# A transformer block on one core: inputs of the feed-forward and its projection weights transposed by DMA transfers instead of by TensorE

### What does this kernel compute?

```python
def _layernorm(x, axis=-1, eps=1e-05):
    m = jnp.mean(x, axis=axis, keepdims=True)
    v = jnp.var(x, axis=axis, keepdims=True)
    return (x - m) / jnp.sqrt(v + eps)
...
def ternary_quant(w_fp32, g=GROUP_SIZE):          # GROUP_SIZE = 64
    w = w_fp32.astype(jnp.bfloat16)
    w_g = w.reshape(-1, g)
    scale = jnp.clip(jnp.mean(jnp.abs(w_g), axis=-1, keepdims=True), 1e-08, None)
    q = jnp.clip(jnp.round(w_g / scale), -1, 1)
    w_hat = (q * scale).reshape(w.shape)
    return w + jax.lax.stop_gradient(w_hat - w)
...
wq_gu = ternary_quant(w_gate_up)                  # (4096, 512)
gu = jnp.einsum('bsd,hd->bsh', x, wq_gu)
gate, up = jnp.split(gu, 2, axis=-1)
h = jax.nn.silu(gate) * up
hn = rms_norm(h)
wq_p = ternary_quant(w_proj)                      # (512, 2048)
return jnp.einsum('bsh,dh->bsd', hn, wq_p)
...
h = _L0_tok_ref(x, ...)
h = h + _L0_attn_ref(_layernorm(h, axis=-1), ...)
h = h + _L0_ffn_ref(_layernorm(h, axis=-1), ...)
```

### What does the change do?

The f32 transposes of the inputs of blocks 1 to 3 by TensorE go away. ScalarE and VectorE split each normalised tile as it lies, tokens in partitions, into `x16_hi` and `x16_lo` (two buffers each), and two DMA transfers with a transpose, issued by SyncE, bring them into `x2_hi` and `x2_lo`. Block 0 keeps the old way. The eight weight tiles `q_val` are likewise transposed by a DMA transfer straight into `w_proj_t`; TensorE's transposes and ScalarE's copies of them go away. SyncE now issues weight loads, transposing transfers and stores in one fixed order. `diag` and `inv` share the memory of `sq_sum`, and two semaphores serve the loads of `w2` in place of eight.

```diff
--- before.py
+++ after.py
@@ -162,7 +162,7 @@
         emb_tr, emb_done = sem("emb_tr"), sem("emb_done")
         b1_tr, b1_ready = sem("b1_tr"), sem("b1_ready")
         w2_first = [sem(f"w2_first{m}") for m in range(KD)]
-        w2_in = [sem(f"w2_in{c}") for c in range(CB)]
+        w2_in = [sem(f"w2_in{i}") for i in range(2)]
         warm = sem("warm")
         b2_in = [sem(f"b2_in{i}") for i in range(2)]
         hid_done, gelu_done = sem("hid_done"), sem("gelu_done")
...
@@ -1134,8 +1134,7 @@
         hn_hi = sb("hn_hi", [P, JF, TW], F16)
         hn_lo = sb("hn_lo", [P, JF, TW], F16)
         y = wo_raw[:, 2:4]
-        diag = sb("diag", [P, TB, T])
-        inv = sb("inv", [P, TW])
+        inv = sq_sum[:, NBLK % 2]
         q_raw = sb("qp_raw", [P, 2, 2 * D])
         q_abs = sb("qp_abs", [P, 2 * D], BF16)
         q_sign = sb("qp_sign", [P, 2 * D], BF16)
@@ -1143,6 +1142,8 @@
         q_scale = sb("qp_scale", [P, G], BF16)
         q_diff = sb("qp_diff", [P, 2 * D], BF16)
         q_val = sb("qp_val", [P, 2 * D], BF16)
+        x16_hi = sb("x16_hi", [P, 2, D], F16)
+        x16_lo = sb("x16_lo", [P, 2, D], F16)
         onesq = sb("onesq", [P, P])
         ms = sb("ms", [P, TB])
         rms = sb("rms", [P, TB])
@@ -1150,7 +1151,6 @@
         ps_gate = ps("ps_gate", [P, 2, TW])
         ps_up = ps("ps_up", [P, 2, TW])
         ps_x = ps("ps_x", [P, KD, T])
-        ps_q = ps_x[:].rearrange("p k t -> p (k t)").bitcast(BF16).rearrange("p (n t) -> p n t", t=P)
         ps_sum = ps("ps_sum", [P, TW])
         ps_y = ps("ps_y", [P, 2, D])
 
@@ -1169,7 +1169,9 @@
             sem("qp_abs_done"), sem("qp_sign_done"), sem("qp_sum_done"), sem("qp_scale_done"), sem("qp_full_done"))
         q_diff_done, q_val_done, q_keep_done, q_kept, q_out_done = (
             sem("qp_diff_done"), sem("qp_val_done"), sem("qp_keep_done"), sem("qp_kept"), sem("qp_out_done"))
-        q_tr, q_stored = sem("qp_tr"), sem("qp_stored")
+        q_tr = sem("qp_tr")
+        x16hi_done, x16lo_done = sem("x16hi_done"), sem("x16lo_done")
+        x2_in = [sem(f"x2_in{i}") for i in range(2)]
 
         def groups(t):
             return t[:].rearrange("p (g w) -> p g w", w=GROUP)
@@ -1177,7 +1179,7 @@
         QTILES = JF // 2
         STARTS = (0, 2, 5, 7, 10, 13, JF + 2, JF + 8)
         EARLY = 6
-        NORM, TURN, SPLIT = 9, 10, 11
+        NORM, SPLIT = 9, 10
 
         def tile_at(m, j, offset):
 
@@ -1190,12 +1192,8 @@
 
             return [j - first] if m == 0 and first <= j < first + TB else []
 
-        def transpose_bank(m, t):
-
-            if m == 1 and t in (1, 2):
-                return ps_y[:, t - 1].rearrange("p (k t) -> p k t", t=T)
-            bank = ps_sum[:] if m == 1 else [ps_gate[:, 0], ps_gate[:, 1], ps_up[:, 0], ps_up[:, 1]][t]
-            return bank.rearrange("p (k t) -> p k t", t=T)
+        def transpose_bank(t):
+            return [ps_gate[:, 0], ps_gate[:, 1], ps_up[:, 0], ps_up[:, 1]][t].rearrange("p (k t) -> p k t", t=T)
 
         def chunks(eng, m, step):
 
@@ -1219,13 +1217,45 @@
 
         @block.sync
         def _(sp):
-            sp.wait_ge(h_done, NB // 2)
-            for u in range(QTILES):
-                wait(sp, q_sign_done, u - 1)
-                sp.dma_start(q_raw[:, u % 2], w_proj[u // QF * P:(u // QF + 1) * P, u % QF * (2 * D):(u % QF + 1) * (2 * D)]).then_inc(q_in[u % 2], 16)
-            for n in range(NB):
+            def load_weights(u):
+                if u < QTILES:
+                    wait(sp, q_sign_done, u - 1)
+                    sp.dma_start(q_raw[:, u % 2], w_proj[u // QF * P:(u // QF + 1) * P,
+                                                         u % QF * (2 * D):(u % QF + 1) * (2 * D)]).then_inc(q_in[u % 2], 16)
+
+            def transpose_weights(u):
+                sp.wait_ge(q_out_done, u + 1)
+                a, f = u // QF, u % QF
+                sp.dma_start_transpose(w_proj_t[:, f * QT:(f + 1) * QT, a * P:(a + 1) * P], q_val[:]).then_inc(q_tr, 16)
+
+            def transpose_x(m, t):
+                n = (m - 1) * TB + t
+                sp.wait_ge(x16hi_done, n + 1)
+                wait(sp, up_mm, (m - 1) * JF)
+                sp.dma_start_transpose(x2_hi[:, m % 2, :, t * T:(t + 1) * T], x16_hi[:, t % 2]).then_inc(x2_in[t % 2], 16)
+                sp.wait_ge(x16lo_done, n + 1)
+                sp.dma_start_transpose(x2_lo[:, m % 2, :, t * T:(t + 1) * T], x16_lo[:, t % 2]).then_inc(x2_in[t % 2], 16)
+
+            def store(n):
                 sp.wait_ge(y_done, n + 1)
                 sp.dma_start(out[n], y[:, n % 2]).then_inc(y_out[n % 2], 16)
+
+            sp.wait_ge(h_done, NB // 2)
+            load_weights(0)
+            load_weights(1)
+            for m in range(2):
+                for j in range(JF):
+                    for u in tile_at(m, j, (2, 4)):
+                        transpose_weights(u)
+                        load_weights(u + 2)
+                    for t in block_at(m, j, SPLIT):
+                        transpose_x(1, t)
+            for m in (1, 2):
+                for t in range(TB):
+                    transpose_x(m + 1, t)
+                    store((m - 1) * TB + t)
+            for n in range(2 * TB, NB):
+                store(n)
             for s in y_out:
                 sp.wait_ge(s, 16 * NB // 2)
 
@@ -1234,7 +1264,7 @@
             nc.gpsimd.memset(onesq[:], 1.0).then_inc(onesq_done, 1)
             for m in range(NBLK):
                 acc = sq_sum[:, m % 2]
-                wait(pool, sum_mm, m - 1)
+                wait(pool, inv_mm, m - 1)
                 pool.wait_ge(sq_done, m * JF + 2)
                 nc.gpsimd.tensor_tensor(acc, sq[:, 0], sq[:, 1], ALU.add).then_inc(acc_done, 2)
 
@@ -1249,17 +1279,14 @@
 
         @block.scalar
         def _(act):
+            def round_first_x(t):
+                act.wait_ge(x2_mm, t + 1)
+                nc.scalar.copy(x2_hi[:, 0, :, t * T:(t + 1) * T], transpose_bank(t)).then_inc(x2hi_done, 1)
+
             def round_x(m, t):
-                u = m * TB + t
-                act.wait_ge(x2_mm, u + 1)
-                wait(act, up_mm, (m - 1) * JF)
-                nc.scalar.copy(x2_hi[:, m % 2, :, t * T:(t + 1) * T], transpose_bank(m, t)).then_inc(x2hi_done, 1)
-
-            def store_proj(u):
-
-                act.wait_ge(q_tr, u + 1)
-                a, f = u // QF, u % QF
-                nc.scalar.copy(w_proj_t[:, bass.ds(f * QT, QT), bass.ds(a * P, P)], ps_q).then_inc(q_stored, 1)
+                act.wait_ge(xn2_done, m * TB + t + 1)
+                wait(act, x2_in[t % 2], 32 * (((m - 1) * TB + t) // 2))
+                nc.scalar.copy(x16_hi[:, t % 2], xn2[:, xn_buffer(m, t)]).then_inc(x16hi_done, 1)
 
             def round_hn(m, j, b):
                 u = m * JF + j
@@ -1274,12 +1301,12 @@
                 act.wait_ge(ms_done, m + 1)
                 nc.scalar.activation(rms[:], ms[:], ACT.Sqrt).then_inc(rms_done, 1)
 
-            round_x(0, 0)
+            round_first_x(0)
             last["store_scale"](NB - 1)
             for half in range(2):
                 last["round_output"](NB - 1, half)
             for t in range(1, TB):
-                round_x(0, t)
+                round_first_x(t)
             last["output_deviations"](4, NB, 2)
             for m in range(NBLK):
                 def chunk(j, b):
@@ -1294,8 +1321,6 @@
                             act.wait_ge(q_in[u_q % 2], 16 * (u_q // 2 + 1))
                             wait(act, q_keep_done, u_q)
                             nc.scalar.activation(q_abs[:], q_raw[:, u_q % 2], ACT.Abs).then_inc(q_abs_done, 1)
-                        for u_q in tile_at(m, j, (4, 7)):
-                            store_proj(u_q)
                         for u_q in tile_at(m, j, (1, 1)):
                             act.wait_ge(q_scale_done, u_q + 1)
                             wait(act, q_kept, u_q)
@@ -1316,7 +1341,7 @@
                     if 0 < m < NBLK - 1:
                         round_x(m + 1, t)
             act.wait_ge(inv_mm, NBLK)
-            nc.scalar.copy(inv[:], ps_sum[:]).then_inc(inv_kept, 1)
+            nc.scalar.copy(inv, ps_sum[:]).then_inc(inv_kept, 1)
             with act.Fori(0, JF // 2) as j2:
                 for b in range(2):
                     round_hn(NBLK - 1, j2 * 2 + b, b)
@@ -1325,22 +1350,28 @@
         def _(dve):
             def norm(m, t):
                 n = m * TB + t
-                wait(dve, x2_mm, n - 3 if m <= 1 else n - 1)
+                if m == 1:
+                    dve.wait_ge(x2_mm, TB)
+                elif m > 1:
+                    dve.wait_ge(x16lo_done, n - TB - 1)
                 nc.vector.tensor_scalar(xn2[:, xn_buffer(m, t)], h[:, n], h_mean[:, n, 0:1], h_rstd[:, n:n + 1],
                                         ALU.subtract, ALU.mult).then_inc(xn2_done, 1)
 
+            def split_first_x(t):
+                dve.wait_ge(x2hi_done, t + 1)
```

(79 more changed lines are left out.)

### What does the profiler show before the change?

How to read it: one execution, slowest core, us unless ns; L and a number is a source line. 1 busy time by engine, 2 the same in 40 slices (tenths; PEclk the granted TensorE clock), 3 DMA queues, 4 the chain that set the end, 5 groups by cost and what they waited for, 6 DMA issues and landing times.

```text
span 740.6 us, 13551 instructions
## 1 busy us (share of the span) xinstructions
PE 705.0 (95%) x4667; PEld 380.4 (51%) x4677; DVE 504.4 (68%) x928; ACT 374.2 (51%) x537; POOL 151.7 (20%) x146
## 2 busy tenths in 40 slices
PE   8999999987999999999898899999999999999997
PEld 4444444664666666666554444444544454444443
DVE  1867778787899788888777886983255532554751
ACT  4666667424536435353555675662166612665310
POOL 6000000271121221212103332441024300333000
PEclk9999999998999999999999999999999999999999
DMA  8589886260000001000001100000000000000011
GB/s 254 164 248 278 237 259 190 95 190 2 1 2 2 2 1 57 0 0 1 1 2 57 58 30 28 1 1 14 30 14 0 0 29 29 0 0 0 1 57 57
DMA packets 25768, 44.24 MB, mean 60 GB/s; under 512 B 5216, under 2 KB 7040, under 8 KB 25728
## 3 DMA queue, kind: packets, MB, share of 16 engines
q1 hardware_dynamic: 24448, 39.52, 17.4%
q0 software_dynamic: 1280, 4.20, 2.0%
HBM read 31.12 MB, written 12.58 MB: 59 GB/s over the span
## 4 chain that ended last, share of the span: by engine, by line
PE 76%; DVE 12%; ACT 5%; issue 4%; DMA 2%; SPq 1%; POOL 0%; DVEq 0%; ACTq 0%; POOLq 0%
PE p_row L483 14%; PE ps_gate L1571 13%; PE ps_up L1571 12%; PE ps_y L1493 7%; PE ps_x L979 7%; PE ps_den L1069 6%; PE ps_up L1501 2%; PE ps_y L1501 2%; PE ps_gate L1501 2%; PE ps_den L1047 2%; DVE rden L838 1%; DVE r_sin L793 1%; DMA h<-in_L_ffn_w_gate_up_dram 1%; PE p_q L492 1%; DVE negmax L820 1%
## 5 line engine op out<-in xcount | busy, mean ns | idle before, releaser
L483 PE MATMUL p_row<-h,act_t 128*128 128x512 f32 x256 | 114.9, 596 | 0.1
L1244 POOL TENSOR_TENSOR wqkv_raw<-wqkv_raw 128x512 f32<-128x512 f32 x56 | 76.1, 1358 | 126.7 <-ACT wqkv_raw L1310 126.7
L1571 PE MATMUL ps_gate<-x_hi,w_gu_t 128*128 128x512 f16 x256 | 98.0, 383 | 1.1 <-DVE x_lo L1336 1.1
L1571 PE MATMUL ps_gate<-x_lo,w_gu_t 128*128 128x512 f16 x256 | 97.8, 382 | 0.0
L1571 PE MATMUL ps_up<-x_lo,w_gu_t 128*128 128x512 f16 x256 | 97.0, 379 | 0.0
L1571 PE MATMUL ps_up<-x_hi,w_gu_t 128*128 128x512 f16 x256 | 97.0, 379 | 0.0
L1428 DVE TENSOR_TENSOR hid<-ps_up,wqkv_raw 128x512 f32<-128x512 f32 (+1 forms) x64 | 44.2, 690 | 67.8 <-ACT wqkv_raw L1289 34.6
L483 PEld LDWEIGHTS p_row<-h,act_t 128*128 128x128 f32 x256 | 46.8, 190 | 51.5 <-issue 50.5
L1310 ACT ACTIVATE wqkv_raw<-hid 128x512 f32<-128x512 f32 (+1 forms) x64 | 40.3, 630 | 40.3 <-DVE hid L1428 39.9
L692 ACT COPY scale<-ps_den 128x512 f32<-128x512 f32 x15 | 8.8, 586 | 92.8 <-PE ps_den L1059 92.8
L1271 ACT CAST hn_hi<-hn_f 128x512 f32 (+1 forms) x64 | 39.3, 616 | 25.7 <-DVE hn_f L1343 22.0
(11 more groups left out here) (207 smaller groups left out, 1386.4 us busy)
## 6 DMA issues: line engine op xcount, KB each, us to landing
h<-in_L_ffn_w_gate_up_dram SPq DMA_DIRECT2D x16, 512.0 KB, 7.1
token_table<-h SPq DMA_DIRECT2D x32, 256.0 KB, 4.1
h<-in_L_tok_W_dram SPq DMA_DIRECT2D x7, 1024.0 KB, 8.1
qp_raw<-in_L_ffn_w_proj_dram SPq DMA_DIRECT2D x8, 512.0 KB, 3.7
out_dram<-wo_raw SPq DMA_DIRECT2D x16, 256.0 KB, 2.0
b_bc<-in_L_tok_b_dram SPq DMA_DIRECT2D x8, 256.0 KB, 6.0
h<-in_L_tok_W_dram SPq DMA_DIRECT2D x4, 256.0 KB, 3.9
wqkv_raw<-in_L_attn_Wq_dram SPq DMA_DIRECT2D x1, 1024.0 KB, 7.2
```

Source lines behind the costliest of these rows:

```text
L483: last = nc.tensor.matmul(p_row[:, j % 2], act_t[:, c % 2, m, j * P:(j + 1) * P], w2[:, c % 2, m], start=(m == 0), stop=(m == KD - 1))
L1244: nc.gpsimd.tensor_tensor(acc, acc, sq[:, b], ALU.add).then_inc(acc_done, 1)
L1571: last = nc.tensor.matmul(bank[:, b], w_gu_t[:, k, bass.ds(col, P)], x[:, m % 2, k], start=(k == 0 and x is x2_hi), stop=(k == KD - 1 and ...
```

### How long did it take before?

| | us |
|---|---|
| time, median of 3 runs (lowest to highest) | 747.31 (747.18 to 747.37) |
| the profiled execution's own time | 742.32 |
| its span in the trace | 740.6 |
| TensorE busy in the span | 705.0 (95%) |
| VectorE, ScalarE, GpSimd busy in the span | 504.4, 374.2, 151.7 |
| TensorE, VectorE, ScalarE busy from 400 to 450 us (block 0) | 46.5, 40.9, 33.9 |
| TensorE, VectorE, ScalarE busy from 590 to 625 us (projection of block 1, inputs of block 3) | 34.8, 11.7, 6.1 |

### What did the forecast say?

TensorE was taken to bound the feed-forward: 8.9 us of transposes plus 2.5 us of waits give 11.4 us at best, 735.9 us; about 1 us charged for transfers makes 737.0 us, range 731.5 to 752.0 us.

### What happened to the run time?

The kernel now needs 1.2% less time.

The changed kernel takes 735.98 us (median of 4 executions, 734.32 to 737.58) against 747.24 us (4 executions, 742.39 to 747.37): 11.3 us less. The ratio of the two kernels is 0.9879, 95% interval 0.9851 to 0.9907, which on 747.24 us is 9.0 us less (6.9 to 11.1).

The account below looks back on a forecast made before the run.

Parts of the forecast that it names:

- TensorE's queue: Feed-forward: eight groups of weight transposes and twelve of input transposes leave TensorE's queue, 3.5 + 5.4 = 8.9 us gained.
- Waits in block 0: TensorE's waits for a signed weight tile (4.4 us) and the last evicted tile (0.6 us) go; about half, 2.5 us, counted.
- charged 1 us for late transfers: 32 transposing transfers added on SyncE's queue cost about 1 us in all, moving 735.9 us to 737.0 us.
- Transfers of 2 to 3 us: Each transposing transfer on SyncE's queue assumed to take 2 to 3 us; plain ones land in 3.7 and 2.0 us.
- two tight places: A weight tile one chunk (3.5 us) behind another; the last input tile, issued 6.9 us before blocks 2 and 3.
- The other side: Transposing transfers take 8 us or more, landing late before blocks 2 and 3: about 757 us; chance of slower 0.26.

### Why was the prediction right, and where it missed?

**The forecast.** 737.0 us was forecast, 735.98 us measured, by way of 10.3 us expected to go. The feed-forward got 10.5 us shorter, between two traces; by the ratio of the whole executions it is 9.0 us (6.9 to 11.1).

**TensorE's queue was the gain: right.** The prediction counted 8.9 us of transposes taken off the engine that sets the end. A group of eight bf16 transposes of a weight tile held TensorE about 0.45 us, one of four f32 transposes of an input tile 0.44 us; by the timeline of the kernel before, 4.7 us of them lay in block 0 and block 1's first chunk, 0.9 us in the rest of block 1, and 1.7 and 2.0 us in the two projections, 9.3 us in all. The main cause of the measured outcome is that time. Done apart, the two halves gave it too: with only the inputs by DMA transfers the feed-forward was 6.4 us shorter, with only the weight tiles 3.7 us (3.6 us of queue; 0.6 us of waiting left at the first projection, and about as much came in block 0), together 10.1 of the 10.5 us. The two projections show it without any wait in the way: they got 1.7 and 2.0 us shorter, just what the transposes had taken there.

**Waits in block 0: size about right, the place wrong.** The prediction expected half of TensorE's 5.0 us of waits for weight tiles back as waits for VectorE's hidden product, and charged 1 us for late transfers, so 1.5 us net. Net it was the 1.2 us by which 10.5 exceeds 9.3: 0.6 us for the copy of the last weight tile ahead of the first projection, and 0.6 us in block 0. But the hidden product cost only 1.3 us; the large wait was one of 3.8 us ahead of block 1, for the low half of its last input tile, with 1.7 us of half-clock products behind it. That place was not among those the prediction named, and "about half" was a guess from VectorE being 82% busy, so that the net came out close was partly luck. Timelines of the changed kernel, VectorE and then SyncE, show how it comes about:

```profile
431.15 1.76 DVE L1419 TENSOR_TENSOR qp_diff<-qp_abs,qp_diff 128x1024 bf16<-128x1024 bf16 x1
432.83 0.53 DVE L1357 TENSOR_SCALAR wo_raw<-h,h_mean,h_rstd 128x512 f32<-128x512 f32 x1
...
435.81 1.50 DVE L1357 TENSOR_SCALAR wo_raw<-h,h_mean,h_rstd 128x512 f32<-128x512 f32 x1
...
438.43 1.20 DVE L1406 TENSOR_REDUCE qp_sum<-qp_abs 128x16 f32<-128x1024 bf16 x1
439.67 0.88 DVE L1409 TENSOR_SCALAR qp_scale<-qp_sum 128x16 bf16<-128x16 f32 x1
440.46 0.68 DVE L1368 TENSOR_TENSOR x_lo<-wo_raw,x_hi 128x512 f16<-128x512 f32 x1
```

```profile
435.92 1.23 SPq L1229 DMA_TRANSPOSE w_proj_t<-qp_val  x1
437.19 0.58 SPq L1223 DMA_DIRECT2D qp_raw<-in_L_ffn_w_proj_dram  x1
437.81 1.20 SPq L1235 DMA_TRANSPOSE x_hi<-x_hi  x1
439.05 1.27 SPq L1237 DMA_TRANSPOSE x_lo<-x_lo  x1
440.37 1.27 SPq L1235 DMA_TRANSPOSE x_hi<-x_hi  x1
441.68 1.27 SPq L1237 DMA_TRANSPOSE x_lo<-x_lo  x1
```

TensorE ended block 0 at 440.5 us. VectorE had the last low half ready at 441.1 us, though its step belongs to chunk 13 of 16: it was two chunks behind. SyncE issued the transfer at 441.7 us, having just issued the high half, at 1.3 us each. It landed some 2.6 us later, and TensorE went on at 444.3 us. So of the wait 1.2 us pass before the issue and some 2.6 us are the flight. The 1.2 us are not VectorE's last step alone: SyncE had been busy without a pause since 435.92 us, when VectorE had just signed a weight tile whose transfer comes first in SyncE's fixed order, and could not have issued the last low half before 441.64 us however early it was ready. With the second buffer, and with less work for VectorE, the same 5.8 us lie between the starts of these two transfers, and what changed was when the first could go. Both VectorE's lateness and that order stand behind the wait; no run changed the order.

**With VectorE's work in block 0 as it is, the waits move and do not leave: shown.** In the changed kernel and five more that kept VectorE's work there, or nearly, TensorE waited for something that hung on VectorE, at one place or another. With the weight tiles alone by DMA it was 4.2 us for a normalised tile. With the inputs alone it was 4.4 us for signed weight tiles. With block 1's input split two chunks earlier it was 2.7 us for the sum of squares and 1.9 us within block 0 (1.4 us for VectorE's hidden product, 0.5 us for ScalarE's SiLU), and the feed-forward took 351.1 us, against 351.2 us with the change as made. With a second buffer for the finished weight tile, so that VectorE did not wait for transfers, it was 3.8 us ahead of block 1 again, and 350.8 us. With that buffer and the earlier split together the wait for the sum was still 2.8 us, and the feed-forward took 350.6 us. Only taking work from VectorE (two of its steps for each weight tile over 64 of 1024 columns, which leaves part of the quantisation out) let TensorE run through block 0 without a wait, and took 5.3 us off: 345.9 us. VectorE still waited 4.1 us for transfers there. The 1.9 us left ahead of block 1 lie within the flight of the last transfer, issued at 434.0 us, before TensorE ended block 0 at 434.7 us, and landed 2.6 us later.

**Transfers of 2 to 3 us, and their two tight places: right, and harmless.** The prediction gave a transposing transfer 2 to 3 us without a row of one; they took 2.5 us (128x512) and 3.1 us (128x1024). It named two places where they could be late: a weight tile that follows the one before by one chunk, and the last input tile ahead of blocks 2 and 3. VectorE did stand at two weight tiles, 2.1 us and 2.0 us, at such places. That cost almost nothing: with a second buffer, and so without those waits, the feed-forward was 0.4 us shorter. The last tile before block 3 was issued at 612.1 us and could land some 2.5 us later, 2 us ahead of the block's first product at 616.8 us; in the projections the whole queue time was gained, 1.7 and 2.0 us. The other side, slower with transfers of 8 us or more, did not come.

The Trainium skill, "VectorE: DVE Perf Modes", section "The three transpose paths", lists 1309 ns for one 128x128 bf16 transpose by DMA and 390 ns on TensorE. No transfer here has a single block. Four blocks landed together in 2.5 us and eight in 3.1 us, so four blocks more cost 0.6 us; on TensorE a bf16 block held the queue 0.45 / 8 = 0.06 us. Where a latency can be covered and TensorE is full, what counts is the queue time given up and not which of the two is the quicker path.

### What carries over to other kernels?

When an engine is full, moving a side task off it gives back that task's queue time, even to a path with several times the latency; check beforehand whether its waits are for an engine that is nearly full too, since those waits do not leave but move to the next place where the two meet. Where the last piece of a transfer chain feeds the next block, the flight comes on top of whatever its producer is late, and moving the steps or adding buffers does not help while the producer has more work than the stretch allows: take work from it. Look as well at what a queue with a fixed order issues ahead of that last piece; no run here had another order. Compare stretches of the traces as well as medians when executions of one kernel differ ahead of the change.

### What did the runs show of the hardware?

A transposing DMA holds SyncE 1.2 to 1.3 us at its issue (1.67 us at the most in the changed kernel), for 128x512 and 128x1024 alike, against 0.58 us for the plain 512 KB load beside it. Four in a row, as for the last two tiles of block 1's input, need 5 us of the queue alone.

Some of VectorE's steps with all operands in SBUF take longer when they start while a GpSimd addition runs. Normalising a tile took 0.53 us at 432.83 us and 1.50 us at 435.81 us, when a GpSimd addition ran from 435.31 us; the comparison of 128x1024 took 1.76 us at 442.99 us, beside one from 442.48 us, and 0.68 us at 421.59 us, beside none:

```profile
435.31 1.71 POOL L1274 TENSOR_TENSOR wqkv_raw<-wqkv_raw 128x512 f32<-128x512 f32 x1 [2.95 <-ACT wqkv_raw L1335]
439.25 1.27 POOL L1274 TENSOR_TENSOR wqkv_raw<-wqkv_raw 128x512 f32<-128x512 f32 x1 [2.23 <-ACT wqkv_raw L1335]
442.48 1.72 POOL L1274 TENSOR_TENSOR wqkv_raw<-wqkv_raw 128x512 f32<-128x512 f32 x1 [1.97 <-ACT wqkv_raw L1335]
```

Such a comparison ended 0.55 us behind the addition, so it seems to have waited for its end. A step that started first was not stretched: the product that signs a weight tile took 0.69 us from 435.20 us. A reduction took 1.22 us at 406.95 us, where an addition was running when it started, and 1.22 us at 414.10 us, beside none. The Trainium skill, "SBUF — State Buffer", section "Who interferes with whom", says that VectorE and GpSimd share a pair of SBUF ports, that a VectorE step with two SBUF inputs, or in a two-port mode, contends for it with a GpSimd step that reads SBUF, and that a reduction does not. The trace agrees in these rows. No run took GpSimd's additions away, so how much of VectorE's lateness is due to them stays open.

The executions start in two ways. The first eight products of `p_hid`, some 8 us into the trace, take 1.14 us in the traces of before, of the weight tiles alone, of the second buffer and of less work for VectorE, and 2.09 us in the other four, at a granted clock shown as 1.00 in before and after. The next eight of `p_row` take 3.67 us in before and 5.22 us in after, and the product behind them starts 3.5 us later (13.10 and 16.59 us). The feed-forward then starts at 378.9 to 381.0 us in the first four and at 382.6 to 383.6 us in the others. Why is open.
